# Attention-weighted GRU: history and targets in one transfer of 20 KB rows, opening steps moved forward

**Trace summary.** One profiled execution on the slowest core, in us unless ns is written; L12 is line 12 of the kernel. 1 busy time (PEld: TensorE's weight loads), 2 busy tenths in 40 slices (PEclk: granted clock), 3 DMA queues, 4 the chain that ended last, 5 costly groups with the idle time before them and its releaser, 6 DMA issues.

```text
span 2207.9 us, 35354 instructions
## 1 busy us (share of the span) xinstructions
PE 2133.8 (97%) x10424; PEld 1756.6 (80%) x10424; DVE 1795.0 (81%) x5257; ACT 1231.3 (56%) x2023; POOL 1020.0 (46%) x805
## 2 busy tenths in 40 slices
PE   7888898898999999999999999999999999999999
PEld 7777787787888888888888888888888888888886
DVE  7889898888777777777777777777777777777777
ACT  0000000004777777777777777777777777777776
POOL 0000000002666666666666666666666666666665
PEclk9999999999999999999999999999999999999999
DMA  9999999998432332342342343333233234234220
GB/s 394 415 414 414 414 414 414 414 414 321 151 145 95 129 156 95 119 166 95 119 164 97 119 147 115 109 138 132 96 136 148 95 126 159 95 119 166 95 96 10
DMA packets 70471, 422.82 MB, mean 192 GB/s; under 512 B 7832, under 2 KB 7960, under 8 KB 49832
## 3 DMA queue, kind: packets, MB, share of 16 engines
q1 hardware_dynamic: 70440, 422.45, 49.5%
HBM read 421.07 MB, written 1.34 MB: 191 GB/s over the span
## 4 chain that ended last, share of the span: by engine, by line
PE 76%; DMA 18%; DVE 4%; SPq 1%; issue 1%; ACT 0%; POOL 0%; DVEq 0%
DMA targ_buf<-in_targ 17%; PE xg_ps L351 4%; PE u_ps L351 4%; PE r_ps L353 4%; PE r_ps L352 4%; PE u_ps L353 4%; PE r_ps L351 4%; PE u_ps L352 4%; PE xg_ps L353 4%; PE xg_ps L352 4%; PE hg_ps L357 4%; PE hg_ps L361 4%; PE u_ps L361 4%; PE hg_ps L358 4%; PE u_ps L357 4%; PE r_ps L361 4%
## 5 line engine op out<-in xcount | busy, mean ns | idle before, releaser
L273 POOL TENSOR_TENSOR x_lo<-hist_buf,x_hi 128x512 fp32r<-128x512 f32 x396 | 513.4, 1296 | 647.5 <-ACT x_hi L494 647.5
L282 POOL TENSOR_TENSOR ua<-u,att_bc 128x512 f32<-128x512 f32 x398 | 518.4, 1302 | 60.7 <-ACT u L507 55.8
L498 ACT ACTIVATE xg_ps<-xg_ps,w_nat 128x512 f32<-128x512 f32 x400 | 264.8, 662 | 391.5 <-PE xg_ps L353 391.5
L646 DVE SCALAR_TENSOR_TENSOR keep<-ua,h_ps 128x512 f32<-128x512 f32 x398 | 273.9, 688 | 229.3 <-POOL ua L282 229.3
L502 ACT ACTIVATE r<-r_ps,gate_bias 128x512 f32<-128x512 f32 x400 | 275.7, 689 | 201.6 <-PE r_ps L353 184.6
L666 DVE TENSOR_TENSOR h_lo<-h_ps,h_hi 128x512 fp32r<-128x512 f32 x398 | 275.3, 692 | 98.0 <-ACT h_hi L512 96.8
L507 ACT ACTIVATE u<-u_ps,gate_bias 128x512 f32<-128x512 f32 x400 | 275.8, 689 | 76.4 <-PE u_ps L361 76.4
L661 DVE SCALAR_TENSOR_TENSOR xg_ps<-hg_ps,w_nat,r 128x512 f32<-128x512 f32 x398 | 298.0, 749 | 0.5 <-PE hg_ps L361 0.5
L655 DVE TENSOR_TENSOR h_ps<-xg_ps,keep 128x512 f32<-128x512 f32 x396 | 276.9, 699 | 13.4
L322 PE MATMUL h_ps<-w_att,hist_buf 128*128 128x129 f32 x1560 | 239.6, 297 | 39.1 <-DVE s_dots L582 21.8
L651 DVE TENSOR_TENSOR xg_ps<-ua,xg_ps 128x512 f32<-128x512 f32 x398 | 274.3, 689 | 0.0
(11 more groups left out here) (93 smaller groups left out, 4047.4 us busy)
## 6 DMA issues: line engine op xcount, KB each, us to landing
hist_buf<-in_hist SPq DMA_DIRECT2D x80, 1280.0 KB, 8.8
att_bc<-att_dram SPq DMA_DIRECT2D x78, 1280.0 KB, 8.3
hist_buf<-in_hist SPq DMA_DIRECT2D x80, 768.0 KB, 18.6
targ_buf<-in_targ SPq DMA_DIRECT2D x80, 768.0 KB, 19.4
hist_buf<-in_hist SPq DMA_DIRECT2D x80, 512.0 KB, 19.5
targ_buf<-in_targ SPq DMA_DIRECT2D x80, 512.0 KB, 17.9
att_bc<-att_dram SPq DMA_DIRECT2D x2, 1024.0 KB, 4.6
x_open<-in_x_open SPq DMA_DIRECT2D x1, 1024.0 KB, 18.4
```

Of the source, the lines that this page charges most:

```text
L273: nc.gpsimd.tensor_tensor(x_lo[s % XB][:, :], x, x_hi[s % XB][:, :].bitcast(F32), ALU.subtract)\
L282: nc.gpsimd.tensor_tensor(ua_sb[g][:, :], u_sb[g][:, :], att_bc[g][c][:, t % TC, :], ALU.mult)\
```

**Old kernel.**

| | us |
|---|---|
| Median of 3 runs (2209.27 to 2210.63) | 2210.16 |
| The profiled execution's own time | 2209.67 |
| Its span in the profile | 2207.9 |
| TensorE busy (share of the span) | 2133.8 (97%) |
| VectorE busy | 1795.0 (81%) |
| ScalarE busy | 1231.3 (56%) |
| GpSimd busy | 1020.0 (46%) |

**Computes.**

```python
aw = jnp.einsum('bti,hi->bth', targets, W_w) + W_b
att = jax.nn.softmax(jnp.sum(aw * history_states, -1, keepdims=True), axis=1)
xu = jnp.einsum('bth,oh->bto', history_states, xu_w) + xu_b     # xr, xg likewise
def step(h, xs):
    xu_t, xr_t, xg_t, a_t = xs
    u = jax.nn.sigmoid(xu_t + h @ hu_w.T + hu_b) * a_t
    r = jax.nn.sigmoid(xr_t + h @ hr_w.T + hr_b)
    g = jnp.tanh(xg_t + r * (h @ hg_w.T + hg_b))
    h = (1.0 - u) * h + u * g
    return (h, None)
h, _ = jax.lax.scan(step, h0, xs)                               # 200 steps
out = jnp.concatenate([h, targets[:, 0]], axis=-1) @ ln2_w.T + ln2_b
```

**Patch.** The host lays history and targets side by side: for each chunk and partition, five steps of 2 KB history and 2 KB targets, in all 20 KB in one run. One transfer fills one pair buffer, which is freed once VectorE is done with its five units; only the very last chunk comes in two parts (three steps and two). The copies of the opening's history (`x_open`, 1 MB) go: ScalarE and GpSimd split and round the first two steps straight from the first chunk of each group while it lies in its buffer. The opening's gates run in bodies 6 and 7 of the second group, not in 8 and 9. The recurrence's reloads fetch the history half of a pair chunk, in runs of 2 KB. GpSimd's order around the first slots changes a little.

```diff
-    PIECES = ((0, 3), (3, TC))
+    HIST, TARG = 0, 1
+    TAIL = 3
     EARLY = 2
+    OPEN = A_ITERS - 4
-        hist_buf = [sb(f"hist_buf{i}", [P, TC, N]) for i in range(BUFS)]
-        targ_buf = [sb(f"targ_buf{i}", [P, TC, KB, P]) for i in range(BUFS)]
+        pair_buf = [sb(f"pair_buf{i}", [P, TC, 2, N]) for i in range(BUFS)]
...
-        x_open = sb("x_open", [P, EARLY, G, N])
...
-            def refill(i, b, g):
-                for q, (_, end) in enumerate(PIECES):
-                    used = 2 * (g * T - BODY + b * TC + end)
-                    sp.wait_ge(a_v, i * (2 * BODY) + used)
-                    load_hist_at(b, g, i * BUFS + b, q)
-                    sp.wait_ge(a_dots, i * (2 * BODY) + (V_BANKS + used))
-                    load_targ_at(b, g, i * BUFS + b, q)
+            def load_pair(b, g, c):
+                sp.dma_start(pair_buf[b][:, :, :, :], pair[g, c, :, :, :, :]).then_inc(pair_in[b], DMA)
+            def load_x(b, g, c):
+                sp.dma_start(pair_buf[b][:, :, HIST, :], pair[g, c, :, :, HIST, :]).then_inc(pair_in[b], DMA)
+            def free(i, b, g):
+                if b == 0:
+                    sp.wait_ge(xl_done, EARLY * (g + 1))
+                sp.wait_ge(a_dots, i * (2 * BODY) + (2 * (g * T - BODY + (b + 1) * TC) + V_BANKS))
...
-            sp.dma_start(x_open[:, :, :, :], x_open_hbm).then_inc(x_open_in, DMA)
...
+            free(A_ITERS - 1, BUFS - 1, 1)
+            for part, landed in ((slice(0, TAIL), pair_in[BUFS - 1]), (slice(TAIL, TC), tail_in)):
+                sp.dma_start(pair_buf[BUFS - 1][:, part, :, :], pair[1, CH - 1, :, part, :, :]).then_inc(landed, DMA)
...
         def _(pool):
...
+            pool.wait_ge(att_in[0][0], DMA)
+            weigh(0, 2, 2)
             for g in range(G):
-                pool.wait_ge(att_in[g][0], DMA)
-                weigh(0, 2 + g, 2 + g)
                 split_low(4 + g, 4 + g, x_of(4 + g))
+            pool.wait_ge(att_in[1][0], DMA)
+            weigh(0, 3, 3)
...
         def _(pe):
...
-            with nc.Fori(1, A_ITERS - 2, engines=(ENGINE.PE,), hint_back_edge=True) as i:
+            with nc.Fori(1, OPEN, engines=(ENGINE.PE,), hint_back_edge=True) as i:
                 for j in range(BODY):
                     unit_a(T, i, j, v_ring)
...
-                unit_a(T, A_ITERS - 2, j, v_ring)
+                unit_a(T, OPEN, j, v_ring)
...
-                unit_a(T, A_ITERS - 1, j, v_last)
+                unit_a(T, OPEN + 1, j, v_last)
+            for j in range(BODY):
+                unit_a(T, OPEN + 2, j, v_last)
+            for j in range(BODY):
+                if j == BODY - TC + TAIL:
+                    pe.wait_ge(tail_in, DMA)
+                unit_a(T, OPEN + 3, j, v_last)
...
         def _(act):
...
+            def split_early(g):
+                act.wait_ge(pair_in[0], (g * A_ITERS + 1) * DMA)
+                for t in range(EARLY):
+                    nc.scalar.activation(x_hi[t * G + g][:, :], pair_buf[0][:, t, HIST, :], ACT.Copy).then_inc(xh_done, 1)
```

More of the change, by code:

```diff
@@ L15, with bass_attention_gru @@
 TC = 5
-def bass_attention_gru(nc, hist, targ, targ0, x_open_hbm, w_att_in, w_all, out):
-    G, CH, H, _, N = hist.shape
+def bass_attention_gru(nc, pair, targ0, w_att_in, w_all, out):
+    G, CH, H, _, _, N = pair.shape
     T = CH * TC
@@ L110, in bass_attention_gru @@
         targ0_in = sem("targ0_in")
-        x_open_in = sem("x_open_in")
+        tail_in = sem("tail_in")
         w_hi_ready = sem("w_hi_ready")
@@ L114, in bass_attention_gru @@
         bias_ready = sem("bias_ready")
-        hist_in = [[sem(f"hist_in{b}{q}") for q in range(len(PIECES))] for b in range(BUFS)]
-        targ_in = [[sem(f"targ_in{b}{q}") for q in range(len(PIECES))] for b in range(BUFS)]
+        pair_in = [sem(f"pair_in{b}") for b in range(BUFS)]
         a_v = sem("a_v")
@@ L155, in x_of @@
             t, g = n // G, n % G
-            return hist_buf[2 * g + t // TC % 2][:, t % TC, :]
+            return pair_buf[2 * g + t // TC % 2][:, t % TC, HIST, :]
         @block.sync
         def _(sp):
[L160 to L186, removed]
-            def refill(i, b, g):
-                for q, (_, end) in enumerate(PIECES):
-                    used = 2 * (g * T - BODY + b * TC + end)
-                    sp.wait_ge(a_v, i * (2 * BODY) + used)
-                    load_hist_at(b, g, i * BUFS + b, q)
-                    sp.wait_ge(a_dots, i * (2 * BODY) + (V_BANKS + used))
-                    load_targ_at(b, g, i * BUFS + b, q)
+            def load_pair(b, g, c):
+                sp.dma_start(pair_buf[b][:, :, :, :], pair[g, c, :, :, :, :]).then_inc(pair_in[b], DMA)
@@ new lines, in load_pair_at, with load_x_at @@
+            def load_pair_at(b, g, c):
+                sp.dma_start(pair_buf[b][:, :, :, :],
+                             pair[g, bass.ds(c, 1), :, :, :, :].rearrange("a p t w n -> p (a t) w n"))\
+                    .then_inc(pair_in[b], DMA)
+            def load_x(b, g, c):
+                sp.dma_start(pair_buf[b][:, :, HIST, :], pair[g, c, :, :, HIST, :]).then_inc(pair_in[b], DMA)
+            def load_x_at(b, g, c):
+                sp.dma_start(pair_buf[b][:, :, HIST, :],
+                             pair[g, bass.ds(c, 1), :, :, HIST, :].rearrange("a p t n -> p (a t) n"))\
+                    .then_inc(pair_in[b], DMA)
@@ L201, in _ @@
             for b in range(BUFS):
-                for q in range(len(PIECES)):
-                    load_hist(b, 0, b, q)
-                    load_targ(b, 0, b, q)
+                load_pair(b, 0, b)
             sp.dma_start(w_nat[:, :], w_all).then_inc(weights_in, DMA)
-            sp.dma_start(x_open[:, :, :, :], x_open_hbm).then_inc(x_open_in, DMA)
             def store_att_lo(g):
@@ L217, in _ @@
                 for b in range(BUFS):
-                    refill(i, b, 0)
+                    free(i, b, 0)
+                    load_pair_at(b, 0, i * BUFS + b)
             for b in range(BUFS):
[L220 to L225, removed]
-                for b in range(BUFS):
-                    refill(i, b, 1)
+                free(A_ITERS, b, 0)
+                load_pair(b, 1, b)
+            with nc.Fori(1, A_ITERS - 1, engines=(ENGINE.SP,), hint_back_edge=True) as i:
+                for b in range(BUFS):
+                    free(i, b, 1)
+                    load_pair_at(b, 1, i * BUFS + b)
+            for b in range(BUFS - 1):
+                free(A_ITERS - 1, b, 1)
+                load_pair(b, 1, CH - BUFS + b)
+            free(A_ITERS - 1, BUFS - 1, 1)
+            for part, landed in ((slice(0, TAIL), pair_in[BUFS - 1]), (slice(TAIL, TC), tail_in)):
+                sp.dma_start(pair_buf[BUFS - 1][:, part, :, :], pair[1, CH - 1, :, part, :, :]).then_inc(landed, DMA)
             store_att_lo(0)
@@ L235, in _ @@
                 sp.wait_ge(a_v, 2 * (UNITS - BODY + (b + 1) * TC))
-                load_chunk(b, b // 2, b % 2)
+                load_x(b, b // 2, b % 2)
             store_att_lo(1)
@@ L254, in _ @@
                         sp.wait_ge(xl_done, used)
-                        load_chunk_at(2 * g + c, g, i * 2 + c)
+                        load_x_at(2 * g + c, g, i * 2 + c)
                         sp.wait_ge(ua_done, used)
@@ L289, in slot @@
                 weigh(i, n, j)
-            for j in range(EARLY * G):
-                split_low(j, j, x_open[:, j // G, j % G, :])
+            for g in range(G):
+                for t in range(EARLY):
+                    split_low(EARLY * g + t, t * G + g, pair_buf[0][:, t, HIST, :])
             pool.wait_ge(att_first_out, 1)
@@ L314, in unit_a @@
                 b = j // TC
-                for q, (begin, _) in enumerate(PIECES):
-                    if j % TC == begin:
-                        pe.wait_ge(hist_in[b][q], (i + (first // BODY + 1)) * DMA)
+                if j % TC == 0:
+                    pe.wait_ge(pair_in[b], (i + (first // BODY + 1)) * DMA)
                 for h in range(2):
@@ L322, in unit_a @@
                         last = nc.tensor.matmul(v[:, k * VC:k * VC + P + 1],
-                                                hist_buf[b][:, j % TC, (2 * h + k) * P:(2 * h + k + 1) * P],
+                                                pair_buf[b][:, j % TC, HIST, (2 * h + k) * P:(2 * h + k + 1) * P],
                                                 w_att[:, :], start=True, stop=True, skip_group_check=True)
@@ L375, in opening_gates @@
             def opening_gates(n):
-                pe.wait_ge(xl_done, n + 1)
+                pe.wait_ge(xl_done, EARLY * G)
                 from_history(u_ps[n], XU, n, True, True).then_inc(u_mm, 1)
@@ L433, in _ @@
                 if j == TC:
-                    pe.wait_ge(a_dots, 2 * (UNITS - BODY) + V_BANKS)
+                    pe.wait_ge(a_dots, 2 * (T + (OPEN + 1) * BODY) + V_BANKS)
                     mark_written(1)
@@ L473, in _ @@
             nc.scalar.preload_act_table(ACT.Exp)
+            def split_early(g):
```

(32 more changed lines are left out.)

**Effect.** Run time went down by 0.6%.

| | before | changed | difference |
|---|---|---|---|
| Median (us) | 2209.84 (6 runs) | 2196.93 (6 runs, 2195.07 to 2197.77) | -12.9 |
| Span of the profiled execution | 2207.9 | 2196.0 | -11.9 |
| Start of the second group's softmax, end of its dots | 524.48 | 507.49 | -17.0 |
| From there to the end of the span | 1683.4 | 1688.5 | +5.1 |

The ratio is 0.994, 95% interval 0.9927 to 0.9953. The change won 17.0 us in the first stage and lost 5.1 us behind it. (The profiled execution of the changed kernel was the slowest of its six, 2197.77 us.)

What follows compares the result with a forecast made beforehand. The DMA engines were taken to bound the attention stage and saturated TensorE the rest; 10.5 us from the rate, 2.5 from the 1 MB and 3 from the lag gave 16 us less: 2194 us, in 8 of 10 cases 2184 to 2203.

Steps and rivals of the forecast that it cites:

- longer rows: Attention stage: 20 KB rows instead of 6 and 4 KB raise 415 GB/s to about 424, 505 us become 495, 10.5 us less.
- The 1 MB of the opening's history: Opening steps of the attention stage: the 1 MB transfer goes, 2.5 us less.
- The lag at the end: End of the attention stage: the opening two bodies earlier leaves some 7 of VectorE's 10 us lag, 3 us less.
- Nothing behind the softmax: From the softmax's start at 524.48 us: order of work stays, TensorE is saturated, so moving that start moves the end.
- The way to the other side: Attention stage and turn: 20 KB rows gain nothing, four 2 KB-row reloads cost 12.6 us more; about 2217 us; slower: 0.05.

**Why the prediction was right, and where its sum was not.**

The kernel was forecast at 2194 us and took 2196.93. The sum of 16 us was three terms and the claim that nothing changes behind the first stage.

**The main cause: longer rows.** The first stage is bound by the DMA engines, and each row costs a fixed time beside its bytes: one packet takes 765 ns for 20 KB, 238 for 6 KB, 162 for 4 KB and 87 for 2 KB, which is 0.0368 ns for each byte and 11 to 12 ns more, an estimate from these four. With 20 KB rows the stage moves 429 GB/s, with the 6 and 4 KB rows of before 415. Shown by taking the row length away alone: with 4 KB rows, one transfer per chunk and all else of the change in place, the stage moved 412 GB/s, the softmax started 21.0 us later than in the changed kernel, and the kernel took 2220.43 us; with 2 KB rows it was 392 GB/s and 2242.98 us. The page "DMA: Bandwidth & Descriptors" of the Trainium skill, in its section "Where 436 GB/s comes from", gives 435 GB/s as the ceiling; the 429 here lie under it. That a chunk now comes in one transfer instead of four has at most a small part: by the rates with 20, 4 and 2 KB rows, the mixed rows of before would move 416 GB/s in transfers of a whole chunk, and they moved 415 (an estimate; 1 to 2 us of the stage).

**That term was too small: 10.5 us, and it was 16.5.** The mechanism was right, the size not. It was read from a stretch of 5 us that showed 421 GB/s with 10 KB rows and was halved once more, to 424 GB/s. That stretch also moved attention rows and lay between two other phases. The packet times of the steady stage come nearer: per engine and chunk 16 packets of 238 and 16 of 161 ns stand against 8 of 765, which is 6.39 against 6.12 us. Divided by the DMA shares of 1.02 and 1.00, since packets overlap a little, that is 2.3%, some 12 us.

**The 1 MB of the opening's history** was put at 2.5 us. The last chunk landed 18.3 us earlier (at 501.2 instead of 519.5 us), and 16.5 and 2.5 make 19.0: it fits to within a microsecond, though it was not tried by itself. (In the five profiles with the same 20 KB rows the last landing lies between 499.8 and 501.6 us, so no such difference is known much better than that.)

**The lag at the end failed.** The prediction read the fall of the DMA share at 514 us as the end of the data, so that VectorE was 10 us late, and let the earlier opening return 3 of them. But a mean over 16 engines falls long before the last one ends: a single stream of packets ran on, and the last chunk landed at 519.5 us. The true lag of the softmax behind the last landing was 5.0 us, and it grew to 6.3. The step that was left out is what the new chunks cost: with 20 KB rows and the opening put back into the last two bodies the lag was 9.5 us, 4.5 more than before. There chunks land as wholes and faster, while VectorE still needs 1.11 us for a unit; which of the two does it was not separated. The earlier opening then returned some 3 us of the 9.5, about what was forecast for it, though these are single profiles (the end of the dots differed by 1.8 us, 509.29 against 507.49). Splitting the last chunk but one in two gained nothing (the dots ended at 508.0 us), since VectorE had hardly waited for that chunk and its own pace closes the stage. So the first stage won 17.0 us: 18.3 at the last landing less 1.3 of lag.

**Nothing behind the softmax, it said; it was 5.1 us.** In the profile of the changed kernel three pieces make them up. At the turn to the recurrence TensorE stands 1.8 us instead of 0.2, since the store of the second group's attention rows took 3.83 us instead of 2.43. In the straight code of the recurrence's last 20 slots VectorE stands with nothing to wait for (2.65 us in the chain), and TensorE stands 1.9 us for it; the granted clock then falls, to a mean of 0.76 over 7 us, which is 3.4 us at the lower level, 1.2 GHz, and costs 1.7 us. Together 5.2 us. The kernel before has no stop at that place. The 2 KB reloads are not at it: the DMA share is 0.01 or less there.

In the packet records both the slow store and the stop lie beside a packet of instructions. The store's last eight rows of 128 started only at 2.39 us, when a 16 KB packet of instructions that had run since 1.20 us was over; two other kernels with a store of 4.5 us show the same, and in those with 2.4 to 2.6 us the packet came at another time or not at all. In VectorE's stop an 8 KB packet of instructions lands 1.4 us before the engine goes on, and so it is, to a tenth of a microsecond, in each such stop of the six kernels that were derived from the changed one. When VectorE's last two bodies of dots were written as a loop, with the same operations, the stop moved to another operation and cost TensorE 1.2 us, without a fall of the clock, and a second one of 1.2 us appeared at the start of the recurrence; so the place of the code has a part in it. All this speaks for fetches of code, but other such packets pass without a stop, no run took one away, and why the kernel before has no such stop is open. With the opening put back TensorE stood 5.94 us some 100 us before the end, again with a packet of instructions landing 1.4 us before it went on; that is the largest piece of what made this kernel 7.0 us slower than the changed one, although its dots ended only 1.8 us later.

**The way to the other side** (20 KB rows gain nothing, 2 KB reloads at half the rate hold up the turn, 2217 us) did not come: the rows gained, and the reloads landed after 8.5 us in the median, where 10 KB rows had taken 8.8. The forecast was close partly by luck: 6.0 us too little on the rate made up for more than half of what it had too much, 4.3 us on the lag and the 5.1 us that were not foreseen.

**What to carry to other kernels.**

When the DMA engines run at a full share, count the packets: each row has a fixed price, and laying out on the host what is always loaded together as one long row per partition is worth about what packet times say (here 4 KB to 20 KB rows, 412 to 429 GB/s). Take the price from the packets of the steady stretch, not from a short mixed one, and take the end of a transfer from its last landing, not from the mean share. Where code is unrolled or moved, look at the whole span for new stops with no visible cause, and look for packets of instructions beside them: they can outweigh the effect that the change was made for (one such stop of 5.94 us stood against the 2 to 3 that the move of the opening is worth).

**What the runs showed that was not expected.**

- One of the 16 packet streams lags: on the last chunk it landed 4.5 us behind the others before (519.5 against 515.0 us) and 4.9 us after (501.2 against 496.3), so that landings follow the slowest stream. Why was not tried.
- A stop of TensorE of 1.9 us was followed by 3.4 us at half clock in the changed kernel. The kernel with the reloads issued earlier had a stop of 1.9 us in the same place without a fall of the clock, so the cost of the same stop differs between executions.
- Stops of 2 to 6 us with no visible releaser depend on where code lies: the same operations written as a loop put VectorE's stop at another operation and added a second one, and with two bodies less of straight code TensorE had one of 5.94 us. In all nine stops a packet of instructions landed 1.3 to 1.4 us before the engine went on.
- One 16 KB packet of instructions held up the last eight rows of a store by 1.4 to 2.1 us (3.83 to 4.55 us instead of 2.43), since a transfer has landed only when its last row has.
